# Early units given a PSUM bank of their own, staging jobs spread anew, and zero matmuls ahead of the first work

### What does this kernel compute?

```python
def reference(x, ctx, A, B, Wr):            # x, ctx: (32, 128, 1024)
    x = x + autocorrelation(layernorm(x), ctx, ctx)   # 8 heads of 128 channels
    x = x + ffn(layernorm(x), A, B, Wr)
    return x

def autocorrelation(Q, K, V):               # per channel, along the 128 positions
    corr = ifft(fft(q) * conj(fft(k))).real
    w, idx = top_k(corr, 9);  w = softmax(w)
    return sum_i w_i * v[min(idx_i + pos, 127)]

def ffn(x, A, B, Wr):                       # 64 experts of rank 16, 16 chosen
    gates = softmax(top_k(x @ Wr.T, 16))    # spread to 64, zero elsewhere
    h = einsum('nd,krd->nkr', x, A)
    return einsum('nkr,kdr->nd', h * G[:, :, None], B) * 2
```

### Which lines change?

For units 0 to 3 (rows 0 and 1) the correlation and its exponentials use bank 1, which serves the expert part from row 2 on, instead of banks 7 and 6. The forward transforms of units 1 to 4 therefore wait only for the copies out of their banks (`ke_r_out`, `ke_i_out`, `q_swapped`, `zc`) and no longer for the choice of delays in the unit before. `JOBS_AT` changes, with the same 33 jobs in all. The load of `x` row 0 into `res[:, 0, :]` is issued at the start instead of in row 1. The small constants are loaded ahead of the second and third third of the split constants, and the first matmul waits for the first third alone. TensorE runs 32 matmuls of 64 partitions each on a zeroed tile, 16 pairs on the lower and upper half, before it waits for the constants; GpSimd zeroes that tile first.

```diff
@@ -47,6 +47,7 @@
 GROUPS = ((0, 512), (512, 800), (800, AWC))
 LN_EPS = 1e-5
 TAKEN = -3.0e38
+WARM_PAIRS = 16
 
 
 PLAIN = ("ident", "corr_inv")
@@ -179,7 +180,8 @@
         P_Q = bank[6]
         P_OUT = (bank[0], bank[2])
         P_KE = P_CORR = bank[7]
-        P_EXP = P_Q
+        P_FIRST = bank[1]
+        FIRST_UNITS = 4
         SCORES = GROUPS[2][1] - GROUPS[2][0] - EXPERTS
         P_SCORE = P_H[2][:, SCORES:SCORES + EXPERTS]
         P_GEXP = P_H[2][:, SCORES + EXPERTS:SCORES + 2 * EXPERTS]
@@ -196,7 +198,7 @@
         jobs += [(b_t[c * L:(c + 1) * L, n:n + CH], bt[0][:, c, n:n + CH], bt[1][:, c, n:n + CH])
                  for n in (0, CH) for c in range(NC)]
 
-        JOBS_AT = (3, 4, 4, 4, 3, 4, 3, 2, 0, 2, 2, 2, 0)
+        JOBS_AT = (2, 4, 3, 3, 3, 3, 4, 3, 0, 3, 3, 2, 0)
         assert sum(JOBS_AT) == len(jobs)
         EARLY = sum(JOBS_AT[:9])
         stage = [t[:, n:n + CH] for t in (y[:, :], res[:, 1, :], act_in[:, :]) for n in (0, CH)]
@@ -254,6 +256,16 @@
         wt_mm, q_mm, ke_mm, t_mm, we_mm, wo_mm, corr_mm, ko_mm, out_mm, h_mm, y_mm = (
             sem(n) for n in ("wt_mm", "q_mm", "ke_mm", "t_mm", "we_mm", "wo_mm", "corr_mm", "ko_mm", "out_mm",
                              "h_mm", "y_mm"))
+
+        def first(u):
+
+            return isinstance(u, int) and u < FIRST_UNITS
+
+        def corr_bank(u):
+            return P_FIRST if first(u) else P_CORR
+
+        def exp_bank(u):
+            return P_FIRST if first(u) else P_Q
 
         def after(eng, s, n):
 
@@ -308,13 +320,19 @@
 
             sp.dma_start(xa[:, :], row_of(x, 0)).then_inc(x_in, 16)
             load_c(0, 0)
-            for n, dst in enumerate(const_stage):
-                sp.dma_start(dst, split_c[:, n * CH:(n + 1) * CH]).then_inc(split_in[n], 16)
+
+            def load_split(n):
+                sp.dma_start(const_stage[n], split_c[:, n * CH:(n + 1) * CH]).then_inc(split_in[n], 16)
+
+            load_split(0)
+            sp.dma_start(sign[:, :], sign_c).then_inc(const_in, 16)
             sp.dma_start(plain[:, :, :], plain_c.rearrange("p (n l) -> p n l", l=L)).then_inc(const_in, 16)
-            sp.dma_start(sign[:, :], sign_c).then_inc(const_in, 16)
             load_c(0, 1)
+            load_split(1)
+            load_split(2)
             for n in range(len(stage)):
                 stage_in(n)
+            sp.dma_start(res[:, 0, :], row_of(x, 0)).then_inc(res_in[0], 16)
             stage_in_after(range(JOBS_AT[0]))
 
             def body(m, k, att, back, ffn, more):
@@ -325,7 +343,7 @@
                     next_row, last_row, done_row = sp.snap(i + 1), sp.snap(i - 1), sp.snap(i - 2)
                 for s in range(2):
                     u = 2 * i + s
-                    if s == 0 and back:
+                    if s == 0 and back and not (isinstance(m, int) and i == 1):
                         after(sp, result, 2 * i - 4)
                         sp.dma_start(res[:, 1 - k, :], row_of(x, last_row)).then_inc(res_in[1 - k], 16)
                     if more:
@@ -385,19 +403,31 @@
                                  c == 0, c == NC - 1)
                 last.then_inc(y_mm, 1)
 
+            pe.wait_ge(zeroed, 1)
+            for _ in range(WARM_PAIRS):
+                nc.tensor.matmul(bank[0][:, :], wt_op[0][0:HALF, 0:L], wt_op[0][0:HALF, :], start=True, stop=True)
+                nc.tensor.matmul(bank[1][:, :], wt_op[0][HALF:L, 0:L], wt_op[0][HALF:L, :], start=True, stop=True)
             pe.wait_ge(const_in, 32)
-            pe.wait_ge(split_ready, len(const_stage))
+            pe.wait_ge(split_ready, 1)
 
             def start_unit(u):
 
                 pe.wait_ge(c_hi, u + 1)
                 pe.wait_ge(c_lo, u + 1)
-                after(pe, marked8, u)
-                after(pe, w_exp, u)
+                if isinstance(u, int) and u <= FIRST_UNITS:
+                    after(pe, ke_r_out, u)
+                    after(pe, ke_i_out, u)
+                else:
+                    after(pe, marked8, u)
+                    after(pe, w_exp, u)
                 three(P_KE[:, :], const("even_fwd_v"), pair(c_op), True, True).then_inc(ke_mm, 1)
                 pe.wait_ge(q_hi, u + 1)
                 pe.wait_ge(q_lo, u + 1)
-                after(pe, top_step, 5 * u - 1)
+                if isinstance(u, int) and u <= FIRST_UNITS:
+                    after(pe, q_swapped, u)
+                    after(pe, zc, u)
+                else:
+                    after(pe, top_step, 5 * u - 1)
                 three(P_Q[:, :], const("even_fwd"), pair(q_op), True, True).then_inc(q_mm, 1)
 
             start_unit(0)
@@ -407,10 +437,14 @@
                 pe.wait_ge(zc, u + 1)
                 pe.wait_ge(ke_r_out, u + 1)
                 pe.wait_ge(ke_i_out, u + 1)
+                if first(u):
+                    after(pe, top_step, 5 * u - 1)
                 for t in range(NT):
-                    last = nc.tensor.matmul(P_CORR[:, t * L:(t + 1) * L], zf[:, t * L:(t + 1) * L], corr_inv,
+                    last = nc.tensor.matmul(corr_bank(u)[:, t * L:(t + 1) * L], zf[:, t * L:(t + 1) * L], corr_inv,
                                             start=True, stop=True)
                 last.then_inc(corr_mm, 1)
+                if isinstance(u, int) and u == 0:
+                    pe.wait_ge(split_ready, len(const_stage))
                 three(P_KO[:, :], const("odd_fwd_v"), pair(c_op), True, True).then_inc(ko_mm, 1)
 
             def body(m, k, att, back, ffn, more):
@@ -591,7 +625,7 @@
                         act.wait_ge(max_negated, u + 1)
                         act.wait_ge(marked8, u + 1)
                         for t in range(NT):
-                            last = nc.scalar.activation(P_EXP[:, t * L:(t + 1) * L], P_CORR[:, t * L:(t + 1) * L],
+                            last = nc.scalar.activation(exp_bank(u)[:, t * L:(t + 1) * L], corr_bank(u)[:, t * L:(t + 1) * L],
                                                         ACT.Exp, bias=neg_max[:, t:t + 1])
                         last.then_inc(w_exp, 1)
                     if s == 1 and back:
@@ -618,6 +652,7 @@
         @block.gpsimd
         def _(pool):
             tt = nc.gpsimd.tensor_tensor
+            nc.gpsimd.memset(wt_op[0][:, :].bitcast(fp32), 0.0)
             nc.gpsimd.memset(minus_half[:, :], -0.5)
             nc.gpsimd.memset(next8[:, :, :], TAKEN).then_inc(zeroed, 1)
 
@@ -700,7 +735,7 @@
                 alone(dve, step, row + 1)
                 nc.vector.bn_aggr(mv[:, n, :], stats[:, n, :, :]).then_inc(done, 1)
 
-            def choose_delays(u, corr_):
+            def choose_delays(u, corr_, exp_):
 
                 alone(dve, corr_mm, u + 1)
                 for t in range(NT):
@@ -721,7 +756,7 @@
                 dve.wait_ge(top_step, 5 * u + 3)
                 dve.wait_ge(w_exp, u + 1)
                 for t in range(NT):
-                    last = stt(w[:, t, :], rest[:, t, :], TAKEN, P_EXP[:, t * L:(t + 1) * L], ALU.is_equal, ALU.mult,
+                    last = stt(w[:, t, :], rest[:, t, :], TAKEN, exp_[:, t * L:(t + 1) * L], ALU.is_equal, ALU.mult,
                                accum_out=w_sum[:, t:t + 1])
                 last.then_inc(top_step, 1)
                 dve.wait_ge(top_step, 5 * u + 4)
@@ -839,7 +874,7 @@
                     if ffn and s == 0:
                         gate_h(1, j)
                     if att:
-                        choose_delays(u, P_CORR)
+                        choose_delays(u, corr_bank(u), exp_bank(u))
                     if ffn and s == 0:
                         gate_h(0, j)
                     if ffn and s == 1:
```

### Where does the old version spend its time?

One profiled execution on the slowest core, in us unless ns is written; L12 is line 12 of the kernel. 1 busy time (PEld: TensorE's weight loads), 2 busy tenths in 40 slices (PEclk: granted clock), 3 DMA queues, 4 the chain that ended last, 5 costly groups with the idle time before them and its releaser, 6 DMA issues.

```text
span 1288.2 us, 24300 instructions
## 1 busy us (share of the span) xinstructions
PE 1222.2 (95%) x6464; PEld 1031.1 (80%) x6464; DVE 993.5 (77%) x3396; ACT 987.9 (77%) x1858; POOL 807.1 (63%) x774
## 2 busy tenths in 40 slices
PE   3449999999999999999999999999999999999997
PEld 2337788888888888888888888888888888888886
DVE  6788877888787788878778887877888787787732
ACT  6878788877878887787888788878878887887720
POOL 2656576676667667666766766676676667666620
PEclk9969999999999999999999999999999999999999
DMA  6321221201111111111111111111111111111010
GB/s 210 104 91 58 66 67 42 66 30 59 65 65 65 41 65 33 56 65 65 65 41 65 37 53 65 65 65 41 65 39 51 65 65 65 41 65 48 11 33 33
DMA packets 29438, 77.04 MB, mean 60 GB/s; under 512 B 4320, under 2 KB 4448, under 8 KB 29408
## 3 DMA queue, kind: packets, MB, share of 16 engines
q1 hardware_dynamic: 29408, 76.69, 17.7%
HBM read 59.90 MB, written 16.78 MB: 60 GB/s over the span
## 4 chain that ended last, share of the span: by engine, by line
PE 89%; DVE 4%; ACT 3%; DMA 1%; issue 1%; SPq 0%; POOL 0%; DVEq 0%; ACTq 0%; POOLq 0%
PE bank L352 27%; PE bank L354 26%; PE bank L353 26%; PE bank L362 4%; PE bank L411 4%; PE bank L430 2%; DVE bt_lo L771 1%; DVE aw_lo L771 1%; DMA res<-a_t 1%; DVE rest L711 0%; DMA res<-x 0%; ACT wo_s L496 0%; ACT qs L496 0%; ACT bank L594 0%; ACT bt_hi L496 0%
## 5 line engine op out<-in xcount | busy, mean ns | idle before, releaser
L352 PE MATMUL bank<-aw_hi,t_hi 128*128 128x288 f32 (+1 forms) x768 | 252.5, 329 | 1.1 <-DVE t_lo L802 1.1
L354 PE MATMUL bank<-aw_hi,t_lo 128*128 128x288 f32 (+1 forms) x768 | 252.7, 329 | 0.0
L353 PE MATMUL bank<-aw_lo,t_hi 128*128 128x288 f32 (+1 forms) x768 | 252.4, 329 | 0.0
L661 POOL TENSOR_TENSOR qs<-qs,ke_i 128x512 f32<-128x512 f32 x64 | 82.6, 1291 | 258.8 <-ACT ke_i L561 258.8
L352 PE MATMUL bank<-bt_hi,t_hi 128*128 128x512 f32 x512 | 202.6, 396 | 1.4 <-DVE t_lo L802 1.1
L353 PE MATMUL bank<-bt_lo,t_hi 128*128 128x512 f32 x512 | 202.5, 395 | 0.0
L354 PE MATMUL bank<-bt_hi,t_lo 128*128 128x512 f32 x512 | 202.4, 395 | 0.0
L352 PEld LDWEIGHTS bank<-aw_hi,t_hi 128*128 128x128 f32 x768 | 144.7, 188 | 14.1 <-issue 1.3
L353 PEld LDWEIGHTS bank<-aw_lo,t_hi 128*128 128x128 f32 x768 | 144.8, 188 | 12.9
L354 PEld LDWEIGHTS bank<-aw_hi,t_lo 128*128 128x128 f32 x768 | 144.8, 188 | 11.5
L496 ACT ACTIVATE ke_r<-bank 64x512 f32<-64x512 f32 x128 | 75.6, 590 | 57.5 <-PE bank L354 56.6
(11 more groups left out here) (113 smaller groups left out, 3481.7 us busy)
## 6 DMA issues: line engine op xcount, KB each, us to landing
xa<-x SPq DMA_DIRECT2D x32, 512.0 KB, 3.3
c<-ctx SPq DMA_DIRECT2D x64, 256.0 KB, 3.5
res<-x SPq DMA_DIRECT2D x32, 512.0 KB, 3.8
out<-y SPq DMA_DIRECT2D x32, 512.0 KB, 2.9
y<-b_t SPq DMA_DIRECT2D x10, 256.0 KB, 3.1
res<-a_t SPq DMA_DIRECT2D x6, 256.0 KB, 4.1
y<-a_t SPq DMA_DIRECT2D x5, 256.0 KB, 3.1
act_in<-a_t SPq DMA_DIRECT2D x5, 256.0 KB, 4.2
```

What stands on the lines that cost most here:

```text
L352: nc.tensor.matmul(dst, st[0], mv_[0], start=start, stop=False)
L353: nc.tensor.matmul(dst, st[0], mv_[1], start=False, stop=False)
L354: return nc.tensor.matmul(dst, st[1], mv_[0], start=False, stop=stop)
L661: tt(qs[:, :], qs[:, :], ke_i[:, s, :], ALU.mult).then_inc(q_terms, 1)
```

### How long did it take before?

| | before |
|---|---|
| time, median of 3 runs | 1289.34 us (1288.55 to 1289.42) |
| profiled execution's own time | 1290.0 us |
| its span in the profile | 1288.2 us |
| PE (TensorE) busy | 1222.2 us, 95% |
| VectorE (DVE) busy | 993.5 us, 77% |
| ScalarE (ACT) busy | 987.9 us, 77% |
| GpSimd (POOL) busy | 807.1 us, 63% |

### What happened to the run time?

The edit cost 0.6% of the run time.

The changed kernel took 1296.73 us (median; 1295.77 to 1297.67) against 1289.38 us before: a ratio of 1.006 with a 95% interval of [1.0047, 1.0072], so 7.35 us slower. Its profiled execution has a span of 1294.6 us, 6.4 us more than before.

What follows compares the result with a forecast made beforehand. ScalarE and VectorE set the pace in the first two rows, TensorE is full later; 0.6 + 0.65 + 1.3 + 1.3 + 0.6 - 1.65 = 2.8 us, taken as 3 us, gave 1286.3 us, range 1283.0 to 1289.6.

Steps and rivals of the forecast that it cites:

- The start of the full stretch: TensorE is busy without a gap from 150 us, nearly from 120; the time moves as much as that stretch's start.
- The gain by row 2: Before row 2, ScalarE and VectorE set the pace; fewer jobs and earlier loads, less added jobs, gain 2.8 us.
- the first term: Start of unit 0: with two jobs ahead instead of three, the copy of the spectrum begins about 0.6 us earlier.
- The early load of the residual row: Takes away VectorE's 3.17 us wait; only about 0.6 us counts, as VectorE next waits for ScalarE.
- The separate bank: Frees a transform that idled 6.27 us; its reader, the copy at 75.02 us, stands behind ScalarE work: about nothing.
- The zero matmuls: At the start, they should end near the constants' arrival and are worth nothing later, since TensorE idles again.
- The step that failed: Row 2: gains from TensorE's shorter waits at warmer clock and less queueing about cover two added jobs' cost, giving 3 us.
- The rival that was named: Unpaired, low-clock zero matmuls hold TensorE to about 15 us; extra jobs stall row 2, ending near 1293 us; slower: 0.08.

### Why was the prediction wrong?

The forecast was 1286.3 us, 3 us faster; the kernel became 7.35 us slower, 1296.73 us. The main cause is the staging of the jobs in row 2. Three jobs stand in each of two slots there (places in a unit where jobs are done), and the late jobs rotate through two staging halves, so ScalarE waits 7.51 us and 3.62 us for the third job's load. With a third staging half, and small tiles packed to make room for it, the changed kernel took 1287.48 us. The kernel before with nothing but the new table of jobs took 1296.91 us, the whole loss.

To follow the lead over the kernel before, the text uses a mark that each unit has once: the start of ScalarE's `neg_max`, the negated maximum of the unit's correlation. Units 0 to 3 are rows 0 and 1, units 4 and 5 are row 2.

- **The start of the full stretch.** The forecast let the time move with the start of the stretch in which TensorE is full. That was right: the changed kernel was 6.54 us late by the mark of unit 5, and its profiled span ended 6.4 us late.
- **The gain by row 2, forecast as 2.8 us.** Right in kind and too small: the lead in unit 3 was 4.50 us. Unit by unit the forecast had +0.6, +1.95 (0.65 + 1.3), +1.9 (1.3 + 0.6) and -1.65; measured were +1.80, +2.28, +1.89 and -1.47. Most of the difference is in the first term. Of its 1.80 us, about 0.66 us come from one job less ahead of the copy of the spectrum, as forecast (from the first weights to that copy it was 1.88 us before and 1.22 us after), and 1.14 us are that ScalarE's first weights were there at 10.30 us instead of 11.44 us. That they came earlier can't be put down to the new order of loads: with the table alone, and the old order, ScalarE took them at 10.35 us, and in the changed kernel without the zero matmuls at 11.21 us.
- **The early load of the residual row, forecast as 0.6 us.** VectorE's 3.17 us wait went, but no gain of it shows beside the new table: with the table alone, where VectorE still waited 2.78 us, unit 2 gained 1.88 us, and unit 3 stood at 84.13 us, no later than the 84.44 us of the changed kernel. That the forecast 1.9 us for unit 2 was met is therefore luck: no share of the early load shows, and one job less gave more than its 1.3 us.
- **The separate bank, forecast as about nothing.** The runs don't speak against it. Its reader, ScalarE's copy, does follow other ScalarE work, and with the old table of jobs all the other parts of the change together gave 1288.76 us against 1289.09 us, within noise.
- **The zero matmuls, forecast as worth nothing later.** Right: without them 1295.86 us against 1296.73 us, with overlapping ranges.
- **The step that failed.** The forecast said of the two jobs moved into row 2 that smaller gains, from shorter waits at a warmer clock and less queueing, would "cover about what these cost", and set their cost as engine work against 1.7 us of idle TensorE. What was left out is where a third job is staged. One line of the kernel, which the diff doesn't touch, gives late jobs `n % 2`. With two jobs in a slot both are loaded ahead; with three, the third's DMA is issued inside the slot. In the trace the first half was free at 102.20 us, when VectorE ended the first of its two subtractions; SyncE stood until 105.06 us at the load of the next `x`, which waits for GpSimd's `q_lo`, issued the weights' load from 105.44 us on, and ScalarE went on at 108.98 us. VectorE's gates and choice of delays stand behind that job in program order, and TensorE behind them, so it idled 6.37 us before its next transform. Apart from that, the two jobs weren't paid for either: with the third staging half the lead still shrank from 4.39 us in unit 3 to 2.52 us in unit 5, and the kernel was 1.61 us faster and not 3.
- **The rival that was named.** The forecast's way to a slower kernel, near 1293 us, had two parts: zero matmuls that don't pair, stay at the low clock and hold TensorE to about 15 us, and extra jobs that stall row 2. The first isn't there: the zero matmuls paired, and the first real matmul began at 8.30 us instead of 10.35 us. The second is what happened, but the forecast gave no mechanism for it, and priced it at nothing in its sum.

The Trainium skill, page "DMA: Bandwidth & Descriptors", section "Anatomy of one DMA — SWDGE (gpsimd) path", says that DMA engines don't wait on semaphores and that such a wait happens on the issuing sequencer before dispatch. The section is on DMAs issued by GpSimd; here SyncE issues them, and the trace agrees for its queue too: the wait for GpSimd shows as 17.3 us of SyncE's queue up to 105.06 us, and the load of weights behind it, whose half was free, left only after it.

### What carries over to other kernels?

Before jobs are moved between slots, count for each slot the jobs against the buffers that they rotate through there: a slot with one job more than buffers put a whole DMA round here (3.5 us of the 7.51 us wait), and all that stood ahead of it in the issuing queue (3.24 us), onto the compute engine that took the job. A table of work and the rule that assigns its buffers are one decision, even if the diff shows only one of them. And follow a gain through to the stage where the bottleneck engine becomes full: a 4.50 us lead at 84 us had become a lag of 6.54 us by 139 us.

### What did the runs show of the hardware?

Two half-height matmuls on the two halves of the array run side by side: the two of a pair start within 0.02 us of each other, and each pair takes the time of one matmul. From pair to pair it is 0.43 us at first and 0.23 us later; between full-height matmuls of the same 512 columns it is 0.43 us in the first unit of the kernel before and 0.23 us in that of the changed kernel. TensorE's timeline of the changed kernel:

```profile
2.18 0.62 PE L408 MATMUL bank<-wt_hi 64*128 64x512 f32 x1
...
2.19 0.63 PE L409 MATMUL bank<-wt_hi 64*128 64x512 f32 x1
...
2.61 0.62 PE L408 MATMUL bank<-wt_hi 64*128 64x512 f32 x1
...
2.62 0.63 PE L409 MATMUL bank<-wt_hi 64*128 64x512 f32 x1
```

The Trainium skill, page "TensorE: Matmul & The Clock Gate", section "Part 3: Packing small matmuls — row/col tiling", says the same of matmuls on distinct row groups, with starts about 4 ns apart.

TensorE's clock was lower after the stall of the engines that feed it: after its 6.37 us of idling the granted clock of 115 to 125 us read 0.72 (1.00 before the change), so part of that stretch was at the lower of the two levels, 1.2 GHz. The spacing of its matmuls of 512 columns says the same: 0.42 us from 116.61 to 117.03 us, and 0.23 us from 121.46 us on. What the lower clock alone cost wasn't measured; it is part of the 9.25 us between this kernel and the one with a third staging half. The granted clock doesn't tell the spacing everywhere: in the kernel before it reads 1.00 from 30 to 50 us, although each such matmul that directly follows another starts 0.42 us or more after it there.
